# Plain fp32 operands on TensorE, every fourth input product on GpSimd, and the Newton step on GpSimd, in a selective-scan kernel

## The chip, the cores and the metric

The kernel runs on one core of one Trainium2 chip. The metric is the device time of one execution in microseconds (us), the median of several. The engines are named as in the profile: PE is TensorE (matmuls; PEld is its weight load), DVE is VectorE, ACT is ScalarE, POOL is GpSimd, SP is SyncE, whose queue issues all DMAs here. Each engine takes its instructions in the order in which they were written, and engines wait for one another on semaphores.

## What is computed

For each of 8 batches, x is 1024 steps (L) of 128 channels (D). It is layer-normalised; a selective scan with a state of 16 per channel runs over the steps forward and, with other weights, backward; a three-layer network with weights of +1 and -1 makes a gate; the output is x plus the product.

```python
xn = (x - mean) / sqrt(var + 1e-5)                    # over the 128 channels
def selective_scan(x, x_proj_w, dt_proj_w, dt_proj_b, A_log, Dp):
    dbc = einsum('bld,nd->bln', x, x_proj_w)
    delta, Bm, Cm = split(dbc, [32, 48])              # 32, 16 and 16 columns
    delta = softplus(delta @ dt_proj_w.T + dt_proj_b)
    deltaA = exp(delta[..., None] * -exp(A_log))
    BX = delta[..., None] * Bm[:, :, None, :] * x[..., None]
    h[t] = deltaA[t] * h[t-1] + BX[t]                 # over the 1024 steps
    return einsum('blds,bls->bld', h, Cm) + Dp * x
s = selective_scan(xn, ...) + reverse(selective_scan(reverse(xn), ...))
g = silu(s2 * relu(s1 * relu(s0 * [xn, -xn] @ w0) * 2 @ w1) * 2 @ w2)   # 256-512-512-128
out = x + s * g
```

## The kernel before

**Units.** The 128 channels of one direction are cut into 16 groups of 8 channels; 8 channels times 16 states fill the 128 partitions. A unit is one group in one direction: 1024 steps on 128 partitions. A batch has 32 units (0 to 15 forward, 16 to 31 backward). For a unit, u = delta * xn has to be replicated from 8 rows to 128 partitions (TensorE, `replicate_u`, L803, a matmul with the 0/1 matrix `spread`, two halves of 512 steps into the two PSUM banks of `u_rep`); VectorE multiplies it by B (`input_term`, L676, the input product, into one of NH = 4 buffers of `h`); ScalarE makes the decay exp(delta*A) of each half in PSUM (`decay_half`, L451) from delta rows that a DMA has replicated (`spread_delta`, L306, 512 KB for each unit); VectorE scans the two halves (`scan`, L695); GpSimd multiplies the states by C (`times_C`, L401); TensorE sums the states of four units at a time into `y` (`sum_states`, L813).

**The order.** Each engine has a function `units` that walks s from 9 to 40 (units 32 to 40 are units 0 to 8 of the next batch), in an opening section, a loop of seven bodies and a closing section. In unit s VectorE does the input product of s, the second half's scan of unit s-1, the first half's scan of unit s, and then what the table `AT` places there. TensorE does `replicate_u(s)`, in every fourth unit the sums, and then the background steps that the list `body` places in unit s: the projections for delta, B and C (L845), the network's layers (net0 L847, net1 L854, net2 L861), and the transposes of xn and of the result (L840, L868). ScalarE does the decay of the second half of s-1 and of the first half of s, then evacuates the background's results, then what `AT` places there. `u_rep` has one buffer: `replicate_u(s+1)` waits for the input product of s (`bx_ready`), and the input product of s+1 waits for `replicate_u(s+1)` (`u_rep_ready`). Two work banks take the background in turn.

**High and low parts.** Matmuls of u and of net1 take fp32r operands (one instruction each; a plain fp32 matmul is two instructions in the trace). So that nothing is lost, u is split: ScalarE rounds it to `u_hi` (L523), VectorE makes `u_lo` = u - `u_hi` (`low_u`, L667), and four DMAs stack 64 rows of each on 128 partitions (`u_stack`, L290). The hidden layer is split the same way: ScalarE writes it twice (L477 and L478), GpSimd (L386) and VectorE (L701) form the low parts, and net1 is two matmuls, high and low, for each pair of tiles.

**Layer norm of the next batch.** In unit 9 VectorE takes the statistics (L575), in 11 aggregates them (L580), in unit 12 ScalarE forms a rough 1/sqrt(var+eps) (L493, L495), in unit 13 VectorE does one Newton step in four small instructions (`inverse`, L586 to L595), in unit 14 ScalarE normalises x (`normalise`, L501, eight instructions), and in unit 17 TensorE transposes. Silu, with two table loads, stands in ScalarE's unit 30 (L487, L488). The softplus has a VectorE step (`log1p`, L656) between ScalarE's and GpSimd's (L380, L392), and `delta_times_x` (L662) makes u on VectorE in units 26 and 9.

Of the kernel before, what the change touches and what calls it, by code (L numbers as in the profile page):

```python
# [26 lines left out]
def build_scan_and_gate(nc, x, x_proj, dt_proj, dt_bias, A_log, D_skip, k0, k1, k2, scales, out):  # L45
# [14 lines left out]
    NH = 4  # L60
# [3 lines left out]
    GPSIMD_TILES = (3, 2)  # L64
    LEAD = 9
    assert D == P and F == BANK and HALVES == 2 and GROUPS == 16
    assert NB > 2 and UNITS % NCG == 0 and UNITS % NH == 0

    def group(k):

        return PER_Q * (k % QUADS) + k // QUADS

# [19 lines left out]
        u_1=9, statistics=9, high_u_1=10, low_u_1=11, aggregate=11, rough_rstd=12,  # L92
        inverse=13, normalise=14, low_h1_half1_gpsimd=15, low_h1_half1_vector=18, exp_0=19, small_0=20, log_0=22,
        log1p_0=23, softplus_0=23, u_0=26, high_u_0=28, low_u_0=28, silu=30,
        low_h1_half0_gpsimd=U, low_h1_half0_vector=U + 2, exp_1=U + 3, small_1=U + 3, log_1=U + 5, log1p_1=U + 6,
# [8 lines left out]
    with ExitStack() as ctx:  # L104
# [8 lines left out]
        spread = sb("spread", [P, GROUPS // 2, P], F32R)  # L113
# [4 lines left out]
        w1 = sb("w1", [P, FM, F], F32R)  # L118
# [15 lines left out]
        eps = sb("eps", [P, 1])  # L134

# [6 lines left out]
        newton = sb("newton", [P, TILES])  # L142
        rstd = sb("rstd", [P, TILES])
        shift = sb("shift", [P, TILES])
        h1_lo = sb("h1_lo", [P, FM, BANK], F32R)
        h1_hi = sb("h1_hi", [P, FM, BANK], F32R)
        hidden = sb("hidden", [P, FM, BANK])
# [8 lines left out]
        u_hi = sb("u_hi", [D, L], F32R)  # L156
        u_lo = sb("u_lo", [D, L], F32R)

        stack = [sb(f"u_stack{d}", [P, 2, L], F32R) for d in range(2)]
# [23 lines left out]
        spread_zero = sem("spread_zero")  # L183
# [5 lines left out]
        const_ready = sem("const_ready")  # L189
# [19 lines left out]
        u_hi_ready = sem("u_hi_ready")  # L209
        u_lo_ready = sem("u_lo_ready")  # L210
        u_stacked = sem("u_stacked")
# [5 lines left out]
        h1_lo_ready = [sem("h1_lo_ready_pool"), sem("h1_lo_ready_dve")]  # L217
# [5 lines left out]
        bx_ready = sem("bx_ready")  # L223
        scanned = [sem(f"scanned{n}") for n in range(HALVES)]
# [51 lines left out]
        def _(sp):  # L276
# [8 lines left out]
            def stack_u(b, d):  # L285

                for place, part, ready in ((0, u_hi, u_hi_ready), (P // 2, u_lo, u_lo_ready)):
                    after(sp, ready, 2 * b + d + 1)
                    for t in range(2):
                        sp.dma_start(stack[d][place:place + P // 2, t, :].bitcast(F32),  # L290
                                     part[t * P // 2:(t + 1) * P // 2, :].bitcast(F32)).then_inc(u_stacked, 16)
# [38 lines left out]
            def units(i, now=True, following=True, more=True):  # L330
                for s in range(LEAD, UNITS + LEAD):
                    m = s + AHEAD
                    if (now and m < UNITS) or (following and m >= UNITS):
                        spread_delta(*((i, m) if m < UNITS else (i + 1, m - UNITS)))
                    if s == AT["u_1"] and now:
                        store_delta(i, 1)
                    if s == AT["low_u_1"] + 1 and now:
                        stack_u(i, 1)
                    if s == AT["low_u_1"] + 2 and now:
                        load_residual(i)  # L340
# [4 lines left out]
                    if s == AT["low_u_0"] + 1 and following:  # L345
                        stack_u(i + 1, 0)
# [12 lines left out]
        def _(pool):  # L359
# [5 lines left out]
            flat = ch[:, 0, :]  # L365
            pool.memset(flat, 0.0).then_inc(spread_zero, 1)
            for n in range(2):
                pool.wait_ge(spread_zero, n + 1)
                pool.affine_select(out=flat.rearrange("p (g s c) -> p g s c", g=GROUPS // 2, s=S),
                                   in_=flat.rearrange("p (g s c) -> p g s c", g=GROUPS // 2, s=S),  # L370
                                   compare_op=ALU.not_equal, fill=1.0, base=-n * P // 2,
                                   pattern=[[-CH, GROUPS // 2], [0, S], [-1, CH]],
                                   channel_multiplier=1).then_inc(spread_built if n else spread_zero, 1)

            pool.memset(gather[:], 0.0).then_inc(gather_zero, 1)

# [5 lines left out]
            def low_h1(b, half):  # L382

                tiles = slice(0, GPSIMD_TILES[half])
                after(pool, h1_ready, FM * (HALVES * b + half) + GPSIMD_TILES[half])
                pool.tensor_tensor(h1_lo[:, tiles, :], hidden[:, tiles, :], h1_hi[:, tiles, :].bitcast(F32),  # L386
                                   ALU.subtract).then_inc(h1_lo_ready[0], 1)

            def softplus(b, d):

                after(pool, log1p_ready, 2 * b + d + 1)
                pool.tensor_tensor(delta[:], delta[:], pos[:], ALU.add).then_inc(delta_ready, 1)  # L392

# [10 lines left out]
            def units(i, first, last, now=True, following=True):  # L404
                for s in range(first, last):
                    if (now and s <= UNITS) or (following and s > UNITS):
                        times_C(*((i, s - 1) if s <= UNITS else (i + 1, s - 1 - UNITS)))
                    if s == AT["small_0"] and following and now:
                        small_log1p(2 * (i + 1))
                    if s == AT["low_h1_half1_gpsimd"] and now:  # L410
                        low_h1(i, 1)
# [511 lines left out]
```

## Time and profile before

| | before |
|---|---|
| median of 3 runs | 1129.58 us (1127.55 to 1129.96) |
| the profiled execution | 1127.47 us, of which the core's span is 1125.5 us |
| busy: DVE / PE / POOL / ACT | 1067.0 / 766.8 / 729.4 / 671.6 us |
| mean granted clock of PE | 0.858 of full speed |
| DMA | 172.6 MB on one queue, 60.6% of the 16 engines' time |

A busy share is an average over the span. How an engine stands to the others is read from its waits and, unit by unit, from the timeline. In the timeline the listed durations of neighbouring instructions overlap a little: what an instruction costs in a chain is the step from its start to the next one's start.

### The profile page before, as it was taken

How to read it: one execution, taken by the hardware profiler on the slowest of the kernel's cores; microseconds unless marked ns; L12 is line 12 of the kernel's file. 1: busy time of each engine (PE TensorE's matmuls, PEld its weight loads, DVE VectorE, ACT ScalarE, POOL GpSimd, SP SyncE). 2: the span in 40 equal slices, each digit the busy share in tenths (PEclk: the TensorE clock that was granted, in tenths of full speed). 3: DMA queues.
4: the chain of work that ended last, by engine and by line, in shares of the span. 5: the costliest groups of instructions: out<-in, count | busy, mean ns of one | idle time of the engine just before them, and what ended most of it. 6: DMA issues, size and time to landing. Idle time of an engine off the chain costs nothing.

```text
span 1125.5 us, 11446 instructions
## 1 busy us (share of the span) xinstructions
PE 766.8 (68%) x2666; PEld 355.1 (32%) x2666; DVE 1067.0 (95%) x1046; ACT 671.6 (60%) x1031; POOL 729.4 (65%) x312
## 2 busy tenths in 40 slices
PE   4676677666667676767767676667667776776574
PEld 2332333323233242323324233242333323233141
DVE  5699999999999999999999999999999999999995
ACT  4656667475665756556575575746657466664543
POOL 2476758567585675757767576765758667585674
PEclk9789988879898788888888898888988879898787
DMA  2857576666646766576475764756656675656651
GB/s 58 203 138 183 150 166 151 158 169 166 156 120 184 166 165 149 133 191 155 136 168 163 168 153 121 181 164 162 168 138 164 157 171 125 164 147 168 169 150 38
DMA packets 72239, 172.73 MB, mean 153 GB/s; under 512 B 7808, under 2 KB 33312, under 8 KB 72224
## 3 DMA queue, kind: packets, MB, share of 16 engines
q1 hardware_dynamic: 72224, 172.57, 60.6%
q8 instruction: 5, 0.08, 0.0%
q14 instruction: 10, 0.08, 0.0%
HBM read 143.18 MB, written 12.58 MB: 138 GB/s over the span
## 4 chain that ended last, share of the span: by engine, by line
issue 40%; DVE 30%; PE 13%; POOL 11%; ACT 3%; DVEq 1%; DMA 1%; POOLq 0%; SPq 0%; ACTq 0%
DVE h L695 16%; POOL ch L401 10%; DVE h L676 9%; PE u_rep L803 4%; PE y L813 4%; PE work L845 2%; PE work L854 1%; PE work L847 1%; DVE stats L575 1%; DVEq L42 1%; DVE pos L662 1%; ACT decay L451 1%; DVE newton L586 1%; DVE x_res L712 1%; DMA d_rep<-delta_rows 1%
## 5 line engine op out<-in xcount | busy, mean ns | idle before, releaser
L401 POOL TENSOR_TENSOR ch<-h,C_rep 128x1024 f32<-128x1024 f32 x256 | 608.8, 2381 | 339.7 <-DVE h L695 338.7
L695 DVE TENSOR_TENSOR_SCAN h<-decay,h 128x512 f32<-128x512 f32 x512 | 610.6, 1232 | 17.8 <-ACT decay L451 17.5
L451 ACT ACTIVATE decay<-d_rep,neg_A 128x512 f32<-128x512 f32 x512 | 350.0, 691 | 347.2 <-DVE h L695 339.9
L803 PE MATMUL u_rep<-u_stack,spread 128*128 128x512 f32 x512 | 230.2, 535 | 320.1 <-DVE h L676 316.3
L676 DVE TENSOR_TENSOR h<-u_rep,B_rep 128x1024 f32<-128x1024 f32 x256 | 307.5, 1201 | 14.6 <-PE u_rep L803 13.0
L803 PEld LDWEIGHTS u_rep<-u_stack,spread 128*128 128x128 f32 x512 | 94.6, 218 | 490.1 <-DVE h L676 465.0
L813 PE MATMUL y<-ch,gather 128*32 128x512 f32 x1024 | 160.1, 755 | 6.5 <-POOL ch L401 6.5
L854 PE MATMUL work<-h_hi,w 128*128 128x512 f32 x256 | 115.6, 452 | 5.4 <-DVE h_lo L701 5.4
L854 PE MATMUL work<-h_lo,w 128*128 128x512 f32 x256 | 108.6, 424 | 0.0
L847 PE MATMUL work<-xnT,w 128*128 128x512 f32 x128 | 75.8, 678 | 3.6 <-ACT C_rep L475 1.9
L861 PE MATMUL work<-hidden,w 128*128 128x512 f32 x128 | 69.7, 672 | 0.0
L386 POOL TENSOR_TENSOR h_lo<-hidden,h_hi 128x1536 fp32r<-128x1536 f32 (+1 forms) x16 | 46.5, 2907 | 26.8 <-ACT h_hi L478 26.8
L854 PEld LDWEIGHTS work<-h_hi,w 128*128 128x128 f32 x256 | 53.8, 210 | 27.7 <-issue 14.7
L813 PEld LDWEIGHTS y<-ch,gather 128*32 128x32 f32 x1024 | 31.1, 127 | 91.8 <-issue 80.3
L854 PEld LDWEIGHTS work<-h_lo,w 128*128 128x128 f32 x256 | 53.4, 209 | 15.8 <-issue 3.3
L477 ACT ACTIVATE hidden<-work,s_net 128x512 f32<-128x512 f32 x64 | 43.3, 677 | 24.9 <-PE work L847 24.6
L480 ACT ACTIVATE hidden<-work,s_net 128x512 f32<-128x512 f32 x64 | 41.7, 675 | 16.0 <-PE work L854 15.8
L392 POOL TENSOR_TENSOR delta<-delta,pos 128x1024 f32<-128x1024 f32 x15 | 35.4, 2357 | 17.4 <-DVE delta L656 17.4
L845 PE MATMUL work<-xnT,w_delta 128*128 128x512 f32 x64 | 45.7, 854 | 0.8 <-ACT xnT L460 0.8
L478 ACT ACTIVATE h_hi<-work,s_net 128x512 fp32r<-128x512 f32 x64 | 43.5, 680 | 0.0
L845 PE MATMUL work<-xnT,w_C 128*128 128x512 f32 x64 | 41.3, 781 | 1.5 <-ACT B_rep L472 1.5
L845 PE MATMUL work<-xnT,w_B 128*128 128x512 f32 x64 | 39.3, 722 | 0.4 <-ACT pos L468 0.4
(81 smaller groups left out, 621.4 us busy)
## 6 DMA issues: line engine op xcount, KB each, us to landing
d_rep<-delta_rows SPq DMA_DIRECT2D x256, 512.0 KB, 4.6
delta_rows<-delta SPq DMA_DIRECT2D x16, 512.0 KB, 5.7
u_stack<-u_hi SPq DMA_DIRECT2D x32, 256.0 KB, 5.9
u_stack<-u_lo SPq DMA_DIRECT2D x32, 256.0 KB, 4.1
x_in<-in_x SPq DMA_DIRECT2D x8, 512.0 KB, 5.4
x_res<-in_x SPq DMA_DIRECT2D x8, 512.0 KB, 5.6
out<-x_res SPq DMA_DIRECT2D x16, 256.0 KB, 2.4
ch<-in_k SPq DMA_DIRECT2D x1, 256.0 KB, 3.1
```

The costliest lines, as they stand in the source:

```text
L386: pool.tensor_tensor(h1_lo[:, tiles, :], hidden[:, tiles, :], h1_hi[:, tiles, :].bitcast(F32), ALU.subtract).then_inc(h1_lo_ready[0], 1)
L401: pool.tensor_tensor(ch[:, s % NCG, :], h[:, s % NH, :], C_rep[s // GROUPS][:], ALU.mult)\
L451: act.activation(decay[:, k, :], d_rep[:, s % ND, steps(s, k)[1]], ACT.Exp, scale=neg_A[:, s // GROUPS, g:g + 1])\
L478: act.activation(h1_hi[:, arg, :], src[:], ACT.Relu, scale=s_net[:, 0:1]).then_inc(h1_ready, 1)
L676: dve.tensor_tensor(h[:, s % NH, :], u_rep[:], B_rep[s // GROUPS][:], ALU.mult).then_inc(bx_ready, 1)
L695: dve.tensor_tensor_scan(into, a, into, initial, ALU.mult, ALU.add).then_inc(scanned[k], 1)
L803: last = pe.matmul(u_rep[:, cols(half)], sel, stack[d][:, t, cols(half)], start=True, stop=True)
L813: last = pe.matmul(y[q * Q:(q + 1) * Q, cols(half)], gather[:, (s % GROUPS) // QUADS, :], ch[:, (s - QUADS + 1 + q) % NCG, cols(half)], st ...
L845: last = pe.matmul(dst[:], w[:, arg, :], xnT[:, cols(half)], start=True, stop=True)
L847: last = pe.matmul(dst[:], w0[:, arg * P:(arg + 1) * P], xnT[:, cols(half)], start=True, stop=True)
L854: last = pe.matmul(dst[:], w1[:, t, arg * P:(arg + 1) * P], part[:, t, :], start=(t == 0 and part is h1_hi), stop=(t == FM - 1 and part is ...
L861: last = pe.matmul(dst[:], w2[:, t, :], hidden[:, t, :], start=(t == 0), stop=(t == FM - 1))
```

## The change

- TensorE's operands are plain fp32. `u_hi`, `u_lo`, `u_stack` and their DMAs go; `replicate_u` multiplies 32 rows of `u` by 32 rows of `spread` (32 contracted rows instead of 128). The hidden layer is kept once (`h1`), and net1 is one fp32 matmul where there were two fp32r ones. The low parts on VectorE and GpSimd, and ScalarE's second copies, go.
- In every fourth unit (s % 4 == 3) TensorE and VectorE leave out the replication and the input product. Instead 32 rows of u are stored to DRAM (`store_u`), a DMA of 512 KB replicates 8 of them onto 128 partitions (`spread_u`, issued five units ahead, two buffers), and GpSimd forms the product (`input_term` there, three units ahead, right behind that unit's `times_C`).
- The Newton step moves to GpSimd (five small instructions, each waiting for the one before), in unit 13 behind `times_C(12)`; ScalarE prepares -0.5*(var+eps) and -mean in two small instructions.
- `h` has 8 buffers instead of 4.

In the diff, `inverse` and the `input_term` that is shown are GpSimd's; VectorE's `input_term` stays for the other units.

```diff
-    NH = 4
+    NH = 8
+    NU = 2
+    U_AHEAD = 5
+    SHARE = 4
+    BX_AHEAD = 3
+    def on_gpsimd(s):
+        return s % SHARE == SHARE - 1
...
-            def stack_u(b, d):
...
+            def store_u(b, d):
+                after(sp, u_ready, 2 * b + d + 1)
+                sp.dma_start(u_rows[d], u[P - P // QUADS:P, d, :]).then_inc(u_stored, 16)
+            def spread_u(b, s):
...
+                if r == 0:
+                    after(sp, u_stored, 16 * (2 * b + d + 1))
+                else:
+                    after(sp, bx_gpsimd_ready, n - NU + (2 if r == PER_Q - 1 else 1))
+                slot = s // SHARE % NU
+                sp.dma_start(u_sb[:, slot, :],
+                             u_rows[d, r * CH:(r + 1) * CH, :].unsqueeze(0).to_broadcast([S, CH, L]))\
+                    .then_inc(u_sb_loaded[slot], 16)
...
+            def inverse(b):
+                after(pool, rough_ready, b + 1)
+                pool.tensor_tensor(square[:], rough[:], rough[:], ALU.mult).then_inc(newton_step, 1)
+                after(pool, newton_step, 5 * b + 1)
+                pool.tensor_tensor(square[:], square[:], half_var[:], ALU.mult).then_inc(newton_step, 1)
...
+            def input_term(b, s):
+                after(pool, u_sb_loaded[s // SHARE % NU], 16 * (UNITS // SHARE // NU * b + s // SHARE // NU + 1))
...
+                pool.tensor_tensor(h[:, s % NH, :], u_sb[:, s // SHARE % NU, :], B_rep[s // GROUPS][:], ALU.mult)\
+                    .then_inc(bx_gpsimd_ready, 1)
...
                     if (now and s <= UNITS) or (following and s > UNITS):
                         times_C(*((i, s - 1) if s <= UNITS else (i + 1, s - 1 - UNITS)))
+                    m = s + BX_AHEAD
+                    if on_gpsimd(m) and ((now and m < UNITS) or (following and m >= UNITS)):
+                        input_term(*((i, m) if m < UNITS else (i + 1, m - UNITS)))
+                    if s == AT["inverse"] and following:
+                        inverse(i + 1)
...
-                    act.activation(hidden[:, arg, :], src[:], ACT.Relu, scale=s_net[:, 0:1])
-                    act.activation(h1_hi[:, arg, :], src[:], ACT.Relu, scale=s_net[:, 0:1]).then_inc(h1_ready, 1)
+                    act.activation(h1[:, arg, :], src[:], ACT.Relu, scale=s_net[:, 0:1]).then_inc(h1_ready, 1)
...
-                after(act, newton_step, 4 * (b + 1))
+                after(act, newton_step, 5 * (b + 1))
...
-                after(pe, bx_ready, n)
+                after(pe, bx_ready, by_vector(b, s))
                 for half in range(HALVES):
-                    last = pe.matmul(u_rep[:, cols(half)], sel, stack[d][:, t, cols(half)],
+                    last = pe.matmul(u_rep[:, cols(half)], spread[rows, g % PER_Q, :], u[rows, d, cols(half)],
                                      start=True, stop=True)
...
-                    for part in (h1_hi, h1_lo):
-                        last = pe.matmul(dst[:], w1[:, t, arg * P:(arg + 1) * P], part[:, t, :],
-                                         start=(t == 0 and part is h1_hi), stop=(t == FM - 1 and part is h1_lo))
+                    last = pe.matmul(dst[:], w1[:, t, arg * P:(arg + 1) * P], h1[:, t, :],
+                                     start=(t == 0), stop=(t == FM - 1))
```

## Rows read from the trace of the kernel before

**Rows 1.** The page: each engine's busy time, share of the span, instructions.
```profile
PE 766.8 (68%) x2666; PEld 355.1 (32%) x2666; DVE 1067.0 (95%) x1046; ACT 671.6 (60%) x1031; POOL 729.4 (65%) x312
```

**Rows 2.** Waits on VectorE over the span: us in total, times, longest.
```profile
DVE h L695 <- ACT decay L451: 17.5, 15, 1.9
DVE h L676 <- PE u_rep L803: 13.0, 6, 7.0
```

**Rows 3.** Stretches: us; PE, PEld, DVE, ACT, POOL busy (count); granted clock, DMA.
```profile
379.66:516.06 136.40, 95.19 (x334) 44.57 (x332) 132.31 (x128) 83.85 (x130) 91.10 (x39) 0.85 0.63 158
409.76:414.19 4.43, 4.43 (x10) 3.51 (x11) 4.43 (x4) 1.38 (x2) 3.60 (x2) 0.50 0.25 68
```

**Rows 4.** Timeline of VectorE: start, us, line, operation; units 17 and 18, then seven bodies' ends.
```profile
379.66 1.20 DVE L676 TENSOR_TENSOR h<-u_rep,B_rep 128x1024 f32<-128x1024 f32 x1
380.77 2.39 DVE L695 TENSOR_TENSOR_SCAN h<-decay,h 128x512 f32<-128x512 f32 x2
383.08 1.20 DVE L676 TENSOR_TENSOR h<-u_rep,B_rep 128x1024 f32<-128x1024 f32 x1
...
73.22 1.19 DVE L676 TENSOR_TENSOR h<-u_rep,B_rep 128x1024 f32<-128x1024 f32 x1
...
1022.75 1.19 DVE L676 TENSOR_TENSOR h<-u_rep,B_rep 128x1024 f32<-128x1024 f32 x1
```

**Rows 5.** Groups of instructions by line: busy us, mean ns of one, idle before.
```profile
L667 DVE TENSOR_TENSOR u_lo<-pos,u_hi 128x1024 fp32r<-128x1024 f32 x16 | 34.7, 2171 | 1.1 <-ACT u_hi L523 1.1
L701 DVE TENSOR_TENSOR h_lo<-hidden,h_hi 128x1024 fp32r<-128x1024 f32 x8 | 20.0, 2504 | 0.0
L701 DVE TENSOR_TENSOR h_lo<-hidden,h_hi 128x512 fp32r<-128x512 f32 x8 | 7.9, 990 | 0.0
L401 POOL TENSOR_TENSOR ch<-h,C_rep 128x1024 f32<-128x1024 f32 x256 | 608.8, 2381 | 339.7 <-DVE h L695 338.7
```

**Rows 6.** Timeline of VectorE: the Newton step in unit 13, up to the next product.
```profile
501.93 1.48 DVE L586 SCALAR_TENSOR_TENSOR newton<-moments,rough 128x8 f32<-128x8 f32 x1
...
504.01 1.23 DVE L676 TENSOR_TENSOR h<-u_rep,B_rep 128x1024 f32<-128x1024 f32 x1
```

**Rows 7.** Timeline of TensorE: replication at full clock, then net2 and net0 in fp32.
```profile
380.91 0.74 PE L803 MATMUL u_rep<-u_stack,spread 128*128 128x512 f32 x2 [1.10 <-DVE h L676]
...
426.89 1.88 PE L861 MATMUL work<-hidden,w 128*128 128x512 f32 x4
428.60 1.02 PE L847 MATMUL work<-xnT,w 128*128 128x512 f32 x2
```

**Rows 8.** Timeline of TensorE: net1 in fp32r; replication followed by the sums.
```profile
404.45 0.39 PE L854 MATMUL work<-h_hi,w 128*128 128x512 f32 x1
404.68 0.40 PE L854 MATMUL work<-h_lo,w 128*128 128x512 f32 x1
...
450.79 0.73 PE L803 MATMUL u_rep<-u_stack,spread 128*128 128x512 f32 x2 [0.97 <-DVE h L676]
451.45 1.92 PE L813 MATMUL y<-ch,gather 128*32 128x512 f32 x16
```

**Rows 9.** Timeline of TensorE: two replications behind idle time, at full and half clock.
```profile
390.20 0.73 PE L803 MATMUL u_rep<-u_stack,spread 128*128 128x512 f32 x2 [2.70 <-DVE h L676]
...
409.76 1.22 PE L803 MATMUL u_rep<-u_stack,spread 128*128 128x512 f32 x2 [2.82 <-DVE h L676]
```

**Rows 10.** Timeline of ScalarE: normalise in unit 14 and the decays behind it.
```profile
504.05 3.19 ACT L501 ACTIVATE x_in<-x_in,shift,rstd 128x128 f32<-128x128 f32 x8
507.14 1.29 ACT L451 ACTIVATE decay<-d_rep,neg_A 128x512 f32<-128x512 f32 x2
```

**Rows 11.** Timeline of VectorE: the scan that waits behind silu in unit 31.
```profile
440.38 2.40 DVE L695 TENSOR_TENSOR_SCAN h<-decay,h 128x512 f32<-128x512 f32 x2 [1.87 <-ACT decay L451]
```

**Rows 12.** Timeline of GpSimd: a small instruction behind its predecessor, at the start.
```profile
1.19 0.29 POOL L362 TENSOR_SCALAR_AFFINE_SELECT ident<-ident 128x128 f32<-128x128 f32 x1 [0.24 <-POOL ident L360]
```

**Rows 13.** The page: DMA issues, KB each, median us from issue to landing.
```profile
d_rep<-delta_rows SPq DMA_DIRECT2D x256, 512.0 KB, 4.6
```

More of the change, by code:

```diff
@@ L155, in build_scan_and_gate @@
         pos = sb("pos", [D, L])
-        u_hi = sb("u_hi", [D, L], F32R)
-        u_lo = sb("u_lo", [D, L], F32R)
-        stack = [sb(f"u_stack{d}", [P, 2, L], F32R) for d in range(2)]
+        u = sb("u", [D, 2, L])
+        u_rows = nc.dram_tensor("u_rows", [2, P // QUADS, L], F32).ap()
+        u_sb = sb("u_sb", [P, NU, L])
         B_rep = [sb(f"B_rep{d}", [P, L]) for d in range(2)]
@@ L283, in load_residual @@
                 sp.dma_start(x_res[:], x[b].rearrange("(j p) d -> p j d", p=P)).then_inc(moved, 16)
-            def stack_u(b, d):
[L287 to L291, printed above, removed]
+            def store_u(b, d):
+                after(sp, u_ready, 2 * b + d + 1)
+                sp.dma_start(u_rows[d], u[P - P // QUADS:P, d, :]).then_inc(u_stored, 16)
+            def spread_u(b, s):
+                n = by_gpsimd(b, s)
+                d, r = s // GROUPS, s % GROUPS // QUADS
+                if r == 0:
[6 more added lines that the diff above has]
+                    .then_inc(u_sb_loaded[slot], 16)
             def store_delta(b, d):
@@ L462, in evacuate @@
                     phase = 2 * b + arg
[L464 to L465 removed]
+                    after(act, delta_ready, phase)
                     after(act, small_ready, phase)
@@ L547, in units @@
                             finish_constants()
-                    if s == AT["high_u_0"] and following:
-                        high_u(2 * (i + 1))
                     if s == AT["exp_1"] and following:
@@ L553, in units @@
                         log_of(i + 1, 1)
-                    if s == AT["high_u_1"] and now:
-                        high_u(2 * i + 1)
             units(-1, opening, LEAD, UNITS + LEAD, now=False)
@@ L688, in scan @@
                 if k == 0:
-                    after(dve, bx_ready, n + 1)
+                    if on_gpsimd(s):
+                        after(dve, bx_gpsimd_ready, by_gpsimd(b, s) + 1)
+                    else:
+                        after(dve, bx_ready, by_vector(b, s) + 1)
                     initial = 0.0
@@ L720, in units @@
                         after(dve, xn_ready, i + 1)
-                    if (now and s < UNITS) or (following and s >= UNITS):
+                    if not on_gpsimd(s) and ((now and s < UNITS) or (following and s >= UNITS)):
                         input_term(*((i, s) if s < UNITS else (i + 1, s - UNITS)))
@@ L732, in units @@
                             prepare_projections()
-                    if s == AT["inverse"] and following:
-                        inverse(i + 1)
-                        if not now:
-                            normalise_first()
-                            finish_weights()
+                    if s == AT["inverse"] and not now:
+                        normalise_first()
+                        finish_weights()
                     if s == AT["log1p_0"] and following:
@@ L754, in units @@
                         delta_times_x(i, 1)
-                    if s == AT["low_u_1"] and now:
-                        low_u(2 * i + 1)
                     if s == AT["gate_y"] and now:
@@ L860, in background @@
                         after(pe, h2_ready, FM * (HALVES * b + half + 1))
-                    last = pe.matmul(dst[:], w2[:, t, :], hidden[:, t, :], start=(t == 0), stop=(t == FM - 1))
+                    last = pe.matmul(dst[:], w2[:, t, :], h2[:, t, :], start=(t == 0), stop=(t == FM - 1))
                     if t < FM - 1:
@@ L872, in units @@
                 for s in range(first, last):
-                    if (now and s < UNITS) or (following and s >= UNITS):
+                    if not on_gpsimd(s) and ((now and s < UNITS) or (following and s >= UNITS)):
                         replicate_u(*((i, s) if s < UNITS else (i + 1, s - UNITS)))
```

151 lines of the change are left out of this document (60 added, 91 removed).

## The prediction

> **What bounds the kernel now.** I read the busy shares first: VectorE is busy 95% of the span, no other engine over 68% [rows 1]. A share is no proof, so the waits on VectorE come next: over the whole span it waits 17.5 us for ScalarE's decay and 13.0 us for the replicated u [rows 2], 7 us of it once at the start. Then a loop body by itself: 132.3 of 136.4 us are VectorE's work, TensorE has 95.2, GpSimd 91.1, ScalarE 83.9 [rows 3]. The seven bodies run from 73.22 to 1022.75, 949.5 us or 135.6 each; the opening takes 73.2 us and the closing 102.7 [rows 4]. So in every stage VectorE's instructions, one behind the other, are the time, and a microsecond taken from them is a microsecond only until another engine is late. The timeline gives the rhythm: a unit is 3.42 us, 1.11 for the input product and 2.31 for two scans [rows 4].
>
> **What leaves VectorE.** Per body: 8 products of 1.11, 8.9 us; the low parts of u, 34.7/8 = 4.3; those of the hidden layer, (20.0+7.9)/8 = 3.5 [rows 5]; the Newton step, 504.01 - 501.93 = 2.1 [rows 6]. Together 18.8 of some 132.1, so 113.3 us of work would be left. Seven times 18.8 is 132 us, were nothing else late.
>
> **TensorE's handshake.** u_rep has one buffer, so the replication has to fit between the end of one product (379.66+1.20 = 380.86) and the start of the next (383.08): 2.22 us [rows 4]. Now it starts 0.05 after the product and takes 0.74 for two fp32r matmuls [rows 7], of which each advances by 0.23 [rows 8], so 0.27 are fixed. In fp32 a matmul is two instructions; four of them advance 428.60 - 426.89 = 1.71 [rows 7]. The new replication is 0.05 + 1.71 + 0.27, with a little more for two weight loads 2.1 us. No row shows 512 columns with 32 contracted rows. The bounds are 0.74 (nothing dearer than now) and twice the columns' time at half clock, 3.8; I take 2.1, since its columns are those of the fp32 matmul of the row beside it. So it just fits, if TensorE is free when the product ends. The 1.2 us that are left in a unit must take the background, which starts some 0.3 us before the product does. Going from 128 output columns to 32 shows a small price: the sums start 0.66 behind a replication, where 0.57 would follow from the same row's columns and fixed part [rows 8]; I add 0.09 once. A unit with background of b us then delays the next product by b - 1.6.
>
> net1 grows too: high and low advance 0.47 together [rows 8], one fp32 matmul 0.855 [rows 7]. With 0.855 for each matmul in the list of background steps the overruns are: unit 37 (five matmuls, 4.28) 2.7; units 21 and 25 (four) 1.8 each; unit 29 (three) 1.0. Where the next unit is GpSimd's, TensorE has 2.3 us more and pays 1.92 for the sums [rows 8]: units 34 with 35 0.8, units 10 with 11 0.6, unit 24 0.7 (it starts early behind log1p). Units 12, 20, 36 (two matmuls) 0.1 each. Sum 9.7 us a body. The bounds are 0, if these fall on the waits below, and 16 (first rival).
>
> The Trainium skill, "TensorEngine Tiling (Array Packing)", Key Properties, says that changing the tiling mode, not just the tile, drains TensorE. The 0.09 us is what this trace shows of it for columns; with a full drain the result would be that of the first rival.
>
> **ScalarE's waits.** Without the product in units 15, 19 and 31 the decay of the unit before is wanted 1.1 us earlier. The Newton step is the worst place. Count from the start of the product of unit 12: its scan of unit 11 ends at 2.3; GpSimd multiplies unit 11 by C until 4.7 (2.38 each [rows 5]), forms the product of unit 15 until 7.0, multiplies unit 12 until 9.4, and only then does five small instructions. A small one takes 0.29 behind a wait of 0.24 [rows 12]; for 8 instead of 128 elements I take 0.35 for both, 1.8 in all (from 1.0 to 2.7), so 11.2. Normalise takes 507.14 - 504.05 = 3.1, the decay behind it 0.7 [rows 10]: 15.0. VectorE wants that decay after three units, at 10.3. Wait: 4.7 us, where there is none now. Queued behind ScalarE's wait are the decays of units 14 and 15, and VectorE behind these. Silu makes VectorE wait 1.87 in unit 31 now [rows 11]; the product that covers 1.1 goes, a copy of 0.6 before silu goes too: 2.4. The delta steps of units 18 and 34: 0.3 each. Sum 7.7 a body, from 4 to 10.
>
> **The clock.** Behind 2.70 us of idle time the replication ran in 0.73, behind 2.82 in 1.22 [rows 9], and that stretch had a granted clock of 0.50, which is 1.2 GHz [rows 3]. In the two long waits on ScalarE TensorE would have nothing for 5.6 and 4.3 us (it finishes its background, and u_rep is taken). The replication behind each takes 3.8 instead of 2.1: 1.65 us beyond the gap, 3.3 a body. Elsewhere TensorE is busier than now, and I expect 2.4 GHz.
>
> **What lies beside other work.** ScalarE's second copies and `u_hi` cost VectorE nothing now; two small instructions more there neither. GpSimd would have 40 products and multiplications of 2.38, four softplus steps of about the same, and the Newton step: 107 us of a body of 134; if the body came down to 107 that cover would be gone. DMA: 64 loads of 512 KB (33.5 MB) and 2 MB of stores come, 16.8 MB of stacks go, so 172.6 MB become 191 and the 60.6% some 70%. On SP's queue the new loads stand ahead of later loads of delta rows; these are asked for about three units (10 us) ahead and land in 4.6 [rows 13], so 0; without that cover, about 2 us for each of 8 loads. The last load of a direction waits for the product of four units before, which costs the next delta load one unit of its lead.
>
> **The sum.** A body: 113.3 + 9.7 + 7.7 + 3.3 = 134.0 us against 135.6, so 1.6 less, 11.4 over seven. Opening: 4.2 us of work go (two products, a low part), 3.5 of overruns come (units 34 to 37): 0.7 less. Closing: 11.6 go (six products, two low parts), some 9 of overruns and waits come, over those of now: 2.6 less. Together 14.7. The profiled span is 1125.5 and its execution 1127.5; after, 1110.8 and 1112.8. The median of the runs before is 2.1 us above the profiled execution, so the forecast is 1129.6 - 14.7 = 1115 us.
>
> **Rivals.** *Slower: the change of tiling empties the array.* Place: entering and leaving each replication. Price: the fixed 0.27 plus 0.09, twice, instead of 0.09 once, so 0.6 more in each of 11 overrunning pairs of a body; 6.7 a body, 47 in the loop, 4 at the end: 1166 us. It decides from 14.7/77 = 0.19 us a pair. For it: an operand of 32 rows among matmuls of 128; against: the 0.09 of rows 8. *Slower: the clock stays as it is.* The mean granted clock of a body is 0.85 [rows 3], so some 28% of the time is at half clock. If 28% of the 24 replications ran there, 6.7 instead of 2, each 1.65 dearer: 7.8 a body, 1170 us. Against it: TensorE would idle less. *Much faster: the waits fall on each other.* While VectorE waits for ScalarE, TensorE gets ahead. If that takes half of its overruns and the clock never falls, a body is 8.1 shorter: 1058 us. The Trainium skill, "TensorE: Matmul & The Clock Gate", Part 1, says that the default state is throttled and that activity releases it; by that a busier TensorE loses less than now. *No effect that can be seen.* The overruns take just what VectorE loses: 1130 us. That GpSimd's products come too late is not a case of its own: each is formed about three units before its scan.
>
> **How the numbers follow.** The forecast is a small difference of large terms (18.8 off, 20.7 back), so its sign is weakly held. What a measurement of this kernel tells from no change is 0.2%, 2.3 us. Chances: forecast, a time between 1095 and 1127, 0.38; much faster, below 1095, 0.15; no effect 0.08; tiling 0.22; clock 0.17. So faster 0.53, same 0.08, slower 0.39. The forecast's own range is 1095 to 1127; the range that should hold 8 in 10 reaches into the cases of both signs, from 1070 to 1165.
>
> **What would show it.** VectorE's busy time near 930 us instead of 1067, its waits up from some 45 to some 180 us, mostly for u_rep and decay; four instructions of the replication in 1.71 us; the longest wait for a decay near 4.7 us in unit 15, once a body; products following each other by 3.42 us wherever a unit has at most one matmul in the background. The forecast is wrong if products without background follow by 3.8 or more (tiling), if replications of 3.4 us stand elsewhere than behind the two long waits (clock), or if VectorE is still busy 90% (waits that fall together).

## The result, and the profile after

The changed kernel takes 1238.4 us (median of 4, 1235.4 to 1242.1) where the kernel before takes 1129.4: a ratio of 1.097, with a 95% interval from 1.093 to 1.101. The forecast was 1115 and its range ended at 1165. The profiled execution is 1242.1 us with a span of 1240.3. Times here and below are medians of a kernel's fast runs; of all the runs, two of the ten of one kernel, the one with 128 rows and the Newton step on VectorE, were over 1.5% above its fastest and are left out.

The page of the changed kernel: busy time, share and instructions by engine, and the chain that ended last by engine.

```profile
PE 1113.0 (90%) x2922; PEld 383.5 (31%) x2922; DVE 935.9 (75%) x920; ACT 622.2 (50%) x966; POOL 830.8 (67%) x402
...
PE 52%; issue 20%; DVE 10%; POOL 9%; ACT 6%; DMA 1%; POOLq 1%; DVEq 0%; SPq 0%; ACTq 0%
```

VectorE's work fell by 131 us [rows 1], close to the 930 us that the prediction named. TensorE's rose by 346 us, and TensorE is now half of the chain (52%). The waits on VectorE (us in total, times, longest), which answer to [rows 2]:

```profile
DVE h L670 <- PE u_rep L779: 181.0, 120, 4.7
DVE h L692 <- ACT decay L473: 95.9, 39, 4.0
```

So 131 us of work were exchanged for some 246 us more of these two waits. One loop body, from the scan behind the longest wait to the same scan a batch later, and three stretches of it (us; PE, PEld, DVE, ACT, POOL busy; granted clock, DMA share, GB/s), which answer to [rows 3]:

```profile
558.89:709.13 150.24, 137.70 (x364) 47.36 (x364) 115.58 (x111) 77.81 (x122) 103.66 (x49) 0.88 0.63 159
562.46:575.48 13.02, 13.02 (x20) 5.06 (x21) 9.30 (x8) 5.36 (x9) 8.24 (x5) 0.50 0.65 158
577.33:630.00 52.67, 49.95 (x146) 17.31 (x142) 43.71 (x36) 29.71 (x43) 39.60 (x17) 1.00 0.69 172
633.12:646.25 13.13, 13.13 (x15) 3.99 (x15) 9.30 (x8) 4.62 (x7) 8.17 (x5) 0.50 0.65 156
```

This body takes 150.24 us where 134.0 were forecast (the others, from this scan to the next, 150.2 to 154.1). Twice in it TensorE works at half clock (0.50, 1.2 GHz) for 13 us without any idle time. TensorE's timeline over the first of these stretches and a little of the full clock behind it (start, us, line, operation, idle time before and its releaser):

```profile
562.46 3.77 PE L779 MATMUL u_rep<-u,spread 32*128 32x512 f32 x4 [4.14 <-DVE h L670]
566.16 1.97 PE L816 MATMUL work<-ident,x_in 128*128 128x128 f32 x8
568.06 3.78 PE L779 MATMUL u_rep<-u,spread 32*128 32x512 f32 x4
571.77 3.78 PE L821 MATMUL work<-xnT,w_delta 128*128 128x512 f32 x4
575.48 1.92 PE L789 MATMUL y<-ch,gather 128*32 128x512 f32 x16
577.33 1.98 PE L779 MATMUL u_rep<-u,spread 32*128 32x512 f32 x4
579.24 1.98 PE L821 MATMUL work<-xnT,w_B 128*128 128x512 f32 x4
581.16 1.98 PE L779 MATMUL u_rep<-u,spread 32*128 32x512 f32 x4
```

The forecast had the first line: a replication at half clock behind the wait on ScalarE. It did not have the next three. The clock stays low through the transposes, a second replication and the delta projection. Over the whole span 39 of the 192 replications ran at half clock, in whole or in part, five in each body.

There is not more half clock than before. The mean granted clock is 0.870 for 0.858, in a body 0.88 for 0.85 [rows 3], which makes some 320 us at half clock in either span (0.142/0.5 of 1125.5 us, 0.130/0.5 of 1240.3). What is new is what it costs. A stretch of the kernel before, where the order is nearly the same (replication, net0, replication, delta projection; its window, then two lines of its TensorE):

```profile
172.33:180.35 8.02, 7.53 (x11) 3.50 (x12) 8.02 (x8) 5.28 (x8) 6.95 (x4) 0.50 0.73 175
```
```profile
172.33 1.22 PE L803 MATMUL u_rep<-u_stack,spread 128*128 128x512 f32 x2 [4.65 <-DVE h L676]
...
176.77 3.62 PE L845 MATMUL work<-xnT,w_delta 128*128 128x512 f32 x4
```

The clock is low for 8 us there too, and VectorE has work all the time: its products start at 171.07, 174.50 and 177.92, 3.4 us apart. An fp32r replication takes 1.22 us at half clock and fits between two products; the fp32 one takes 3.77, and the products of the changed kernel wait.

What VectorE waited for in this body, the longer waits from its timeline:

```profile
566.27 1.23 DVE L670 TENSOR_TENSOR h<-u_rep,B_rep 128x1024 f32<-128x1024 f32 x1 [1.56 <-PE u_rep L779]
571.88 1.22 DVE L670 TENSOR_TENSOR h<-u_rep,B_rep 128x1024 f32<-128x1024 f32 x1 [2.08 <-PE u_rep L779]
577.47 2.40 DVE L692 TENSOR_TENSOR_SCAN h<-decay,h 128x512 f32<-128x512 f32 x2 [2.06 <-ACT decay L473]
...
588.71 1.23 DVE L670 TENSOR_TENSOR h<-u_rep,B_rep 128x1024 f32<-128x1024 f32 x1 [2.01 <-PE u_rep L779]
...
629.55 2.40 DVE L692 TENSOR_TENSOR_SCAN h<-decay,h 128x512 f32<-128x512 f32 x2 [2.71 <-ACT decay L473]
...
637.02 1.23 DVE L670 TENSOR_TENSOR h<-u_rep,B_rep 128x1024 f32<-128x1024 f32 x1 [1.65 <-PE u_rep L779]
642.73 1.23 DVE L670 TENSOR_TENSOR h<-u_rep,B_rep 128x1024 f32<-128x1024 f32 x1 [2.18 <-PE u_rep L779]
648.24 2.40 DVE L692 TENSOR_TENSOR_SCAN h<-decay,h 128x512 f32<-128x512 f32 x2 [1.97 <-ACT decay L473]
653.40 1.23 DVE L670 TENSOR_TENSOR h<-u_rep,B_rep 128x1024 f32<-128x1024 f32 x1 [1.65 <-PE u_rep L779]
...
677.99 1.23 DVE L670 TENSOR_TENSOR h<-u_rep,B_rep 128x1024 f32<-128x1024 f32 x1 [1.49 <-PE u_rep L779]
690.25 2.40 DVE L692 TENSOR_TENSOR_SCAN h<-decay,h 128x512 f32<-128x512 f32 x2 [2.34 <-ACT decay L473]
...
709.13 2.40 DVE L692 TENSOR_TENSOR_SCAN h<-decay,h 128x512 f32<-128x512 f32 x2 [3.81 <-ACT decay L473]
```

With eight more that are not shown (0.97, 2.01, 1.03, 0.29 and 2.87 behind the background of units 24, 25, 29, 36 and 37; 0.21, 1.37 and 0.29 behind that of units 9, 11 and 12) the waits of the body add up to 34.55 us, and 115.58 + 34.55 = 150.13 is the body. Sorted by the terms of the forecast:

| term, us a body | forecast | measured | which waits |
|---|---|---|---|
| VectorE's work | 113.3 | 115.6 | |
| waits in and right behind half-clock stretches | 4.7 | 14.6 | 566.27, 571.88, 577.47; 637.02 to 653.40; 677.99 |
| overruns of the background at full clock | 8.2 | 9.2 | behind units 21 (588.71), 24, 25, 29, 36, 37 |
| Newton with normalise, and silu | 7.1 | 6.5 | 709.13, 629.55 |
| units 9 to 13 | 0.7 | 4.2 | 690.25 and three short ones |
| sum | 134.0 | 150.1 | |

In the forecast's column the 4.7 are the clock's 3.3, the two delta steps (0.6), and units 34 with 35 (0.8), which now stand right behind such a stretch. This row has 9.9 of the 16.1 us by which the body is longer than forecast.

### The profile page after: what moved, and what is told of

It is laid out like the page before. It is cut to its first block, busy times and chain, and to the rows that moved or that the text cites. A ratio compares the mean times of both kernels' runs of the same rounds, so it can differ in the third digit from the quotient of the medians.

```text
span 1240.3 us, 12030 instructions
## 1 busy us (share of the span) xinstructions
PE 1113.0 (90%) x2922; PEld 383.5 (31%) x2922; DVE 935.9 (75%) x920; ACT 622.2 (50%) x966; POOL 830.8 (67%) x402
## 4 chain that ended last, share of the span: by engine, by line
PE 52%; issue 20%; DVE 10%; POOL 9%; ACT 6%; DMA 1%; POOLq 1%; DVEq 0%; SPq 0%; ACTq 0%
PE u_rep L779 23%; PE work L828 13%; PE work L821 7%; POOL ch L425 6%; DVE h L692 6%; PE y L789 4%; DVE h L670 3%; PE work L823 2%; ACT decay L473 2%; POOL h L415 2%; ACT x_in L523 2%; PE work L835 1%; PE work L816 1%; PE y L798 1%; ACT L508 1%
## 5 line engine op out<-in xcount | busy, mean ns | idle before, releaser
L779 PE MATMUL u_rep<-u,spread 32*128 32x512 f32 x768 | 447.9, 708 | 98.2 <-DVE h L670 98.2
L670 DVE TENSOR_TENSOR h<-u_rep,B_rep 128x1024 f32<-128x1024 f32 x192 | 233.4, 1216 | 182.5 <-PE u_rep L779 181.0
L779 PEld LDWEIGHTS u_rep<-u,spread 32*128 32x128 f32 x768 | 145.2, 209 | 368.7 <-issue 206.1
L828 PE MATMUL work<-h,w 128*128 128x512 f32 x512 | 253.8, 639 | 0.0
L415 POOL TENSOR_TENSOR h<-u_sb,B_rep 128x1024 f32<-128x1024 f32 x64 | 150.6, 2353 | 26.3 <-DMA u_sb<-u_rows 26.3
L828 PEld LDWEIGHTS work<-h,w 128*128 128x128 f32 x512 | 98.0, 202 | 156.9 <-issue 147.7
L789 PE MATMUL y<-ch,gather 128*32 128x512 f32 x1024 | 130.2, 628 | 8.8 <-POOL ch L425 8.8
L500 ACT ACTIVATE h<-work,s_net 128x512 f32<-128x512 f32 x64 | 44.0, 687 | 170.6 <-PE work L828 170.5
L835 PE MATMUL work<-h,w 128*128 128x512 f32 x128 | 67.7, 654 | 0.0
L498 ACT ACTIVATE h<-work,s_net 128x512 f32<-128x512 f32 x64 | 43.5, 680 | 36.2 <-PE work L823 35.5
L821 PE MATMUL work<-xnT,w_delta 128*128 128x512 f32 x64 | 60.1, 1095 | 0.8 <-ACT xnT L482 0.8
L655 DVE SCALAR_TENSOR_TENSOR delta<-delta,small 128x1024 f32<-128x1024 f32 x16 | 39.3, 2456 | 0.7 <-ACT delta L539 0.7
L835 PEld LDWEIGHTS work<-h,w 128*128 128x128 f32 x128 | 22.6, 197 | 42.1 <-issue 42.1
L402 POOL TENSOR_TENSOR small<-small,ez 128x1024 f32<-128x1024 f32 x15 | 35.3, 2351 | 0.0
```

The source lines that it names most:

```text
L415: pool.tensor_tensor(h[:, s % NH, :], u_sb[:, s // SHARE % NU, :], B_rep[s // GROUPS][:], ALU.mult)\
L500: act.activation(h2[:, arg, :], src[:], ACT.Relu, scale=s_net[:, 1:2]).then_inc(h2_ready, 1)
L670: dve.tensor_tensor(h[:, s % NH, :], u_rep[:], B_rep[s // GROUPS][:], ALU.mult).then_inc(bx_ready, 1)
L779: last = pe.matmul(u_rep[:, cols(half)], spread[rows, g % PER_Q, :], u[rows, d, cols(half)], start=True, stop=True)
L789: last = pe.matmul(y[q * Q:(q + 1) * Q, cols(half)], gather[:, (s % GROUPS) // QUADS, :], ch[:, (s - QUADS + 1 + q) % NCG, cols(half)], st ...
L821: last = pe.matmul(dst[:], w[:, arg, :], xnT[:, cols(half)], start=True, stop=True)
```

## The experiments

The theory after the first look (A): replications over 32 rows leave TensorE at half clock for much longer than replications over 128 rows do, so that each long idle time costs a stretch and not one replication. The rivals: changing between 32 and 128 rows is dear at any clock (B), or the Newton step's place is the cause, as it makes the longest idle time (C).

**All 128 rows.** The replication contracts all 128 rows of u with a selection matrix in which eight rows hold ones and 120 only zeros. TensorE's instructions, their columns and the results are the same.

```diff
+        wide = sb("wide", [P, GROUPS, P])
...
-                    last = pe.matmul(u_rep[:, cols(half)], spread[rows, g % PER_Q, :], u[rows, d, cols(half)],
+                    last = pe.matmul(u_rep[:, cols(half)], wide[:, g, :], u[:, d, cols(half)],
                                      start=True, stop=True)
```

> Edit: every replication is an fp32 matmul over all 128 rows of u (the 0/1 matrix is padded with zeros); nothing else changes, the columns streamed are the same. Theory A (32-row matmuls do not bring the clock back): the two stretches of 13 us at half clock in a body shrink to about 5 us, some 9 us a body; and the 0.2 us for each way in and out of the 32-row arrangement goes, some 4 us a body: about 1238 - 13*7.5 = 1140 us. Theory B (only the change of arrangement costs): 1205 us, the half-clock stretches stay at 13 us. Theory C (both are beside the point, ScalarE's wait for the Newton step is what costs): 1230 us or more.

Measured: 1127.3 us, 0.999 of the kernel before (0.997 to 1.001); 111 us less than the changed kernel, with the same number of TensorE's instructions, and 13 us less than theory A had expected. A body of it (the profiled execution, 1121.8 us, is the fastest of ten), its one long half-clock stretch, and TensorE's timeline there and in a stretch of full clock:

```profile
507.48:643.32 135.84, 120.92 (x364) 48.15 (x364) 116.57 (x111) 77.90 (x122) 103.86 (x49) 0.95 0.71 176
511.04:516.32 5.28, 5.28 (x12) 3.10 (x13) 3.71 (x4) 2.08 (x4) 4.21 (x3) 0.50 0.71 196
```
```profile
511.04 3.78 PE L788 MATMUL u_rep<-u,wide 128*128 128x512 f32 x4 [5.14 <-DVE h L678]
514.61 1.91 PE L828 MATMUL work<-ident,x_in 128*128 128x128 f32 x8
516.32 2.11 PE L788 MATMUL u_rep<-u,wide 128*128 128x512 f32 x4
518.27 1.88 PE L833 MATMUL work<-xnT,w_delta 128*128 128x512 f32 x4
...
527.75 3.60 PE L840 MATMUL work<-h,w 128*128 128x512 f32 x8
531.19 1.88 PE L788 MATMUL u_rep<-u,wide 128*128 128x512 f32 x4
532.90 2.31 PE L840 MATMUL work<-h,w 128*128 128x512 f32 x5
```

The idle time before is longer (5.14 for 4.14 us), and the clock falls here too. But the second replication and the delta projection run at full clock again: the stretch ends after 5.3 us and not after 13. This body has 116.57 us of work and 135.84 - 116.57 = 19.3 us besides; the forecast had 113.3 and 20.7. The rows also give the price of changing the number of rows. Between neighbours of 128 rows a replication at full clock takes 532.90 - 531.19 = 1.71 us; the one over 32 rows takes 579.24 - 577.33 = 1.91, and the four matmuls between two of them 1.92, where the same four take 1.71 [rows 7]. That is 0.2 on each side of the change.

**128 rows where the clock is low.** Only units 1, 2, 9, 17 and 18, the five of a body that run at half clock, contract 128 rows; the other 19 keep 32.

```diff
+                    if s in (1, 2, 9, 17, 18):
+                        last = pe.matmul(u_rep[:, cols(half)], wide[:, g, :], u[:, d, cols(half)],
```

> Edit: only the replications of units 1, 2, 9, 17 and 18, which come behind idle stretches of TensorE, run over 128 rows; the other 19 of a body keep 32 rows. Theory A: the half-clock stretches shrink to about 5 us, 9 us a body less: about 1170 us. Theory B: 5 of 24 changes of arrangement go, about 1230 us, stretches stay at 13 us. Theory C: 1238 us.

Measured: 1158.6 us, 1.027 of before (1.025 to 1.029), 11 below theory A's figure. So five replications of 24 give back 80 of the 111 us. The 31 us that separate this kernel from the one with 128 rows everywhere go with the 19 others, 31/152 = 0.2 us for each of 152 in the span. An overrun at full clock grows by 0.4, the two sides together (behind units 21 and 37 VectorE waits 1.89 and 2.87 us here, 1.50 and 2.48 there), and VectorE waits for nine of the 19 in a body. The clock has little part in the 31 us, as 21 replications are slow here and 20 there, but the mean granted clock does differ, 0.930 for 0.958. B holds for most of that part. At the same rate the change of rows has some 8 of the 80, and about 70 are left for the clock.

**64 and 96 rows.** The same kernel with 64 rows of a zero-padded matrix, then with the first 96 rows (the units that VectorE forms all have their rows there).

```diff
-                rows = slice(g // PER_Q * Q, (g // PER_Q + 1) * Q)
+                rows = slice(g // (GROUPS // 2) * P // 2, (g // (GROUPS // 2) + 1) * P // 2)
...
+                    last = pe.matmul(u_rep[:, cols(half)], wide[:P - Q, g, :], u[:P - Q, d, cols(half)],
```

The first two lines are of the kernel with 64 rows, the last is of that with 96.

> The changed kernel with every replication over 64 rows of u and of a zero-padded selection matrix, instead of 32. Theory A (the number of rows sets whether TensorE's clock comes back behind an idle time): stretches at a granted clock of 0.50 between the 5.5 us of 128 rows and the 13 us of 32, and a time between 1140 and 1220 us. Theory B (only 128 rows against fewer counts, through the change of arrangement): stretches of 13 us as with 32 rows, 1225 to 1245 us.

> The changed kernel with every replication over the first 96 rows of u and of the selection matrix (those of every unit that VectorE forms lie there), instead of 32. Theory A (the clock and the step between arrangements hang on whether the matmul takes the array as one, not on how many rows hold data): as with 128 rows, 1120 to 1135 us, half-clock stretches of 5 to 6 us behind the decay wait of unit 15. Theory B (the time hangs on the number of rows that work): between the two, 1150 to 1210 us, with half-clock stretches between 5.5 and 13 us.

Measured: 1238.6 us with 64 rows (1.096 to 1.099 of before), 1137.0 with 96 (1.006 to 1.009). The same place of the body, first with 64 rows, then with 96:

```profile
562.80 3.78 PE L788 MATMUL u_rep<-u,wide 64*128 64x512 f32 x4 [4.17 <-DVE h L679]
566.51 1.97 PE L825 MATMUL work<-ident,x_in 128*128 128x128 f32 x8
568.41 3.78 PE L788 MATMUL u_rep<-u,wide 64*128 64x512 f32 x4
572.12 3.77 PE L830 MATMUL work<-xnT,w_delta 128*128 128x512 f32 x4
575.82 1.92 PE L798 MATMUL y<-ch,gather 128*32 128x512 f32 x16
```
```profile
518.62 3.78 PE L788 MATMUL u_rep<-u,wide 96*128 96x512 f32 x4 [5.13 <-DVE h L678]
522.20 1.91 PE L828 MATMUL work<-ident,x_in 128*128 128x128 f32 x8
523.90 2.41 PE L788 MATMUL u_rep<-u,wide 96*128 96x512 f32 x4
```

Sixty-four rows are the same as 32, to 0.3 us in the time and in every step of the stretch (13.0 us). Ninety-six are nearly the same as 128. With 64 rows theory A's range fails and B's holds; with 96 A's is missed by 2 us and B's by 13. So it is not the number of rows in proportion: there is a step between 64 and 96. The Trainium skill, "TensorEngine Tiling (Array Packing)", Available Configurations, lists tilings of the array's rows for 64 and for 32 and none for 96, and the step falls there. The 10 us between 96 and 128 rows (29 slow replications in the span for 20) show that the rows count for a little too; why wasn't tried.

**The Newton step back on VectorE,** with 32 rows, and then with 128. `inverse` is VectorE's, as in the kernel before; all else is the changed kernel, or the one with 128 rows.

```diff
-                pool.tensor_tensor(square[:], rough[:], rough[:], ALU.mult).then_inc(newton_step, 1)
...
+                dve.scalar_tensor_tensor(out=newton[:], in0=moments[:, :, 1], scalar=EPS, in1=rough[:],
+                                         op0=ALU.add, op1=ALU.mult).then_inc(newton_step, 1)
```

> Edit: the Newton step alone goes back to VectorE (four instructions in unit 13), the rest of the change stays. Theory C: ScalarE's wait of 3.8 us a body in unit 15 goes, VectorE's work grows by 2.1, and with the idle stretch of TensorE the half clock behind it goes too (1.6 + 2.2 + 2.0 us): about 7.6 us a body, 1185 us. Theory A, if the idle stretch stays long enough for the clock to fall: only 1.7 us a body, 1226 us.

> The changed kernel with every replication over 128 rows, and the Newton step back on VectorE. Theory A: with the clock held by 128 rows, the 4.2 us wait for a decay in unit 15 goes and 2.9 us of VectorE's work come: 1110 to 1125 us. Rival: as with 32 rows, where moving the Newton step back cost 17 us because an idle time of 3 us then led to half clock: above 1127 us.

Measured: 1255.2 us with 32 rows (1.109 to 1.114), so slower than the change by 17 us, and 1119.3 with 128 (0.988 to 0.996; the profiled execution, 1109.4, is one of the fastest). With 32 rows both theories' figures, 1185 and 1226, were missed. Theory C falls: the wait for a decay in unit 15 goes from 3.81 to 0.28 us, and the time rises. The two kernels differ in the rows alone, and their timelines of TensorE at this place compare most directly; 32 rows, then 128:

```profile
567.45 3.43 PE L780 MATMUL u_rep<-u,spread 32*128 32x512 f32 x4 [3.07 <-DVE h L669]
570.81 1.97 PE L817 MATMUL work<-ident,x_in 128*128 128x128 f32 x8
572.71 3.78 PE L780 MATMUL u_rep<-u,spread 32*128 32x512 f32 x4
576.42 3.78 PE L822 MATMUL work<-xnT,w_delta 128*128 128x512 f32 x4
```
```profile
504.46 3.48 PE L789 MATMUL u_rep<-u,wide 128*128 128x512 f32 x4 [3.26 <-DVE h L677]
507.79 1.04 PE L829 MATMUL work<-ident,x_in 128*128 128x128 f32 x8
```

Behind an idle time of three microseconds the clock falls in both. With 128 rows it is full again at the transposes (1.04 for 1.97 us); with 32 rows the same replication leads to three more operations at half speed. The step on VectorE costs 2.9 us and saved 3.5 of waiting, but with 32 rows the idle time of 3.07 still starts the stretch, and in unit 29 another one appears (a replication of 3.26 behind 1.86 us idle).

**Without GpSimd's products.** All 32 products of a batch stay with VectorE and TensorE.

```diff
-        return s % SHARE == SHARE - 1
+        return False
```

> Edit: the share of GpSimd is undone, VectorE and TensorE make all 32 products of a batch (no second load of u); plain fp32 and the Newton step on GpSimd stay. If TensorE bounds the changed kernel, 8 replications of 1.9 us more a body come on top, less what its idle stretches take up: 1290 to 1320 us. If the missing cover of the product in front of ScalarE's waits is what costs, the kernel gets faster than 1238 us.

Measured: 1352.0 us (1.197 to 1.201), TensorE busy 1269.9 us of a span of 1356.7; 32 us above the range that was expected for a kernel bound by TensorE. The products on GpSimd are worth 114 us in the changed kernel, in which they spare TensorE eight replications of 32: VectorE's waits for u rise to 296.5 us without them, and those for a decay fall to 26.0.

**The other way round: the kernel before, with single parts of the change.** First GpSimd's products alone, with the high and low parts, the fp32r matmuls and VectorE's Newton step of before. Then net1 in plain fp32 besides.

```diff
+    NU = 2
+    U_AHEAD = 5
+    SHARE = 4
+    BX_AHEAD = 3
...
+            def input_term(b, s):
+                after(pool, u_sb_loaded[s // SHARE % NU], 16 * (UNITS // SHARE // NU * b + s // SHARE // NU + 1))
```
```diff
-                    for part in (h1_hi, h1_lo):
-                        last = pe.matmul(dst[:], w1[:, t, arg * P:(arg + 1) * P], part[:, t, :],
...
+                    last = pe.matmul(dst[:], w1[:, t, arg * P:(arg + 1) * P], h1[:, t, :],
```

> The kernel before, with GpSimd forming the product of every fourth unit as in the change, and nothing else of the change: high and low parts, fp32r matmuls and the Newton step on VectorE stay, and h keeps 4 buffers. Theory A (the change lost its gain on TensorE alone, through fp32 replications of 32 rows): here VectorE's 8.9 us a body are saved and TensorE has a replication of 0.74 us, so 7 x 8.9 = 62 us in the loop and some 9 at its ends go, less the decay waits, which grow by some 3 us a body: 1075 to 1090 us, and waits for u_rep stay below 25 us. Theory B (GpSimd's products slow VectorE or its waits, by the shared access to SBUF): 1110 to 1130 us, VectorE's busy time above 1005 us. Theory C (the change's slowness sits in GpSimd's products coming late): above 1130, with waits of VectorE for GpSimd's h.

> As the previous kernel, and net1 in plain fp32 besides (one matmul of full 128 rows, no high and low part of h1); only the replication of u keeps its fp32r high and low parts. Theory A: VectorE loses another 3.5 us a body, and the longer net1 (0.855 for 0.47 a matmul) fits behind a replication of 0.74, because 2.6 us are left in a unit: units 21, 25 and 37 overrun by some 1 us each: 1060 to 1085 us. Theory D (net1 in fp32 is what delays the products of the changed kernel): 1110 us or more, with waits for u_rep of over 60 us.

Measured: 1074.5 us (0.951 to 0.954 of before), and 1067.1 (0.944 to 0.948). Both beat both kernels. The first lies 0.5 us below theory A's range, though its VectorE is busy 1007.6 us, over the 1005 that theory B named (the Newton step there takes 3.2 us for 2.1, see the last section); the second lies in A's range. The second one's page and its waits for u:

```profile
PE 806.5 (76%) x2538; PEld 331.1 (31%) x2538; DVE 985.1 (92%) x966; ACT 635.8 (60%) x967; POOL 847.0 (80%) x360
...
DVE h L729 <- PE u_rep L854: 13.3, 11, 6.5
```

VectorE is the bound again (92%), and it waits 13.3 us for u, of which 6.5 are one wait. Its loop body is 128.1 us (the last Newton instruction stands at 98.14 and, six bodies on, at 866.79). So GpSimd's products and net1 in fp32 bring some 62 us: VectorE's work falls by 82 us of the 99 that the prediction's subtraction has for them (8.9 + 3.5 a body). The large losses are in the replication of u. The runs make a ladder, each kernel with one thing more than the one above it, but for the fourth, in which the low part of u goes from VectorE and `h` gets its 8 buffers as well:

| replication of u | net1 | products on GpSimd | Newton step | us |
|---|---|---|---|---|
| fp32r, 128 rows | fp32r | none | VectorE | 1129 |
| fp32r, 128 rows | fp32r | every fourth | VectorE | 1074 |
| fp32r, 128 rows | fp32 | every fourth | VectorE | 1067 |
| fp32, 128 rows | fp32 | every fourth | VectorE | 1119 |
| fp32, 128 rows | fp32 | every fourth | GpSimd | 1127 |
| fp32, 32 rows (the change) | fp32 | every fourth | GpSimd | 1238 |

The largest steps are the two of the replication: 52 us for fp32 at 128 rows, though VectorE has less to do there, and 111 for 32 rows. The step of 8 us between them is small beside these two kernels' own scatter (1109 to 1126, and 1122 to 1131), though their intervals against before don't overlap.

## Why the prediction was wrong

**What leaves VectorE: right.** 18.8 us a body were to leave and 113.3 to stay; 115.6 stayed. Most of the 2.3 are broken overlaps: a product that starts behind a wait is followed after 1.14 us and not 1.11 [rows 4], and the scans before a wait last their listed 2.39 and not 2.31: 0.11 for each of 20 waits.

**TensorE's handshake: right in kind, its last term mis-sized.** At full clock products follow by 3.45 us with one matmul in the background (behind unit 13, 698.37 to 701.82 in the trace), and behind unit 20, with two, by 3.42 (579.78 to 583.20). The overruns that were listed measured 9.2 for 8.2. The change of rows was taken as 0.09 once, from a change of columns; it is 0.2 on each side. 0.4 less the 0.09 that was counted is above the 0.19 us a pair from which the first rival was to decide. Its 31 us alone exceed the 14.7 that were to be gained. The row that the 0.09 came from shows 128 rows on both sides, so it could not show this. The Trainium skill, "TensorEngine Tiling (Array Packing)", Key Properties, speaks of a drain there; the trace agrees, with 0.2 us on each side where the rival had 0.36.

**ScalarE's waits: right where they were named.** Newton and normalise 3.8 for 4.7 (the five instructions on GpSimd start 0.28 us after one another, where 0.35 was taken for each; that is 0.4 of the 0.9), silu 2.7 for 2.4. One wait was missed: in unit 11 VectorE waits 2.34 us for a decay, because ScalarE stands at a net1 result whose matmuls TensorE does late in unit 10, behind the third stretch of half clock.

**The clock: wrong, and the step that decided.** "The replication behind each takes 3.8 instead of 2.1: 1.65 us beyond the gap, 3.3 a body" has the right places and the right 3.8, but priced one replication at each. What followed at half clock (transposes, another replication, four matmuls of a projection) was left out, though the rows of before had it: in the 4.43 us at 0.50 of [rows 3] ten instructions run, not one replication, and elsewhere in that trace the clock is low for 8.02 us of such work. It cost VectorE nothing there, because fp32r replications fit between its products at half clock (1.22 us in a gap of 2.22 [rows 4]) and the fp32 ones, with 3.77, don't. "Elsewhere TensorE is busier than now, and I expect 2.4 GHz" was wrong too: TensorE is busy 90% of the span, and it was at half clock while it was busy all the time. The clock and its backlog cost 14.6 us a body where 4.7 stood. Of the signs that the prediction named this rival's came true: replications of 3.6 to 3.8 us stand in five places of a body, not in two. The second rival named the clock and gave 1170: it had more slow replications (28% for 39 of 192, 20%; by the 0.85 of a body it would have been 30%) but again charged each with itself alone. The Trainium skill, "TensorE: Matmul & The Clock Gate", Part 1, says that activity releases the throttle; the stretch of 13.02 us with 13.02 us of TensorE's work at 0.50 doesn't follow from that sentence alone, as TensorE was active all the time.

**What was to be hidden: right.** VectorE never waits for a product of GpSimd's, and GpSimd waits for the replicated u only once, at the start. The queue moves 191.4 MB, as forecast.

**What stays open.** The runs show that the clock returns late behind fp32 replications of 32 or 64 rows and early behind those of 96 or 128. What in these matmuls makes the difference isn't shown, as nothing here varies the rows without the arrangement except 96 against 128. Nor is 128 rows alone enough for an early return: the stretch of 8.02 us in the kernel before has replications of 128 rows, in fp32r. The sum came close where the clock cost about what was assumed: with 128 rows VectorE waits 1.57 and 1.13 us behind the two long idle times, for 1.65 each, and a body measured 135.8 us for 134.0. In part that is luck, as 3.3 us more work stand against 1.4 us less waiting, and the kernel's time, 1127.3 us, is no faster than before and just past the end of the 1095 to 1127 that were forecast.

## What to carry to other kernels

Here a matmul over 32 or 64 rows saved nothing in time against one over 128 with zeros in the weights, and it cost 111 us: 0.2 us at each change of arrangement and a clock that stayed at half for 13 us. When an edit makes an engine idle for some microseconds, price not the next instruction at half clock but all that is queued until the clock is back, and look in the trace for a return behind the same kind of work. The same half clock can be free in one kernel and dear in the next: ask whether the longer instructions still fit between those that wait for them. Test the parts of a change by themselves: two of the four gave some 62 us together, and the replication of u took back more than two and a half times that.

## What the runs showed of the hardware

The clock's late return behind 32 or 64 rows, and the 0.2 us, are told above. Besides, an instruction of VectorE on 8 columns can take as long as one of GpSimd's on 1024. In the kernel with fp32r and net1 in fp32, VectorE's second Newton instruction, the next one, and GpSimd's multiplication at that time:

```profile
479.58 2.28 DVE L642 SCALAR_TENSOR_TENSOR newton<-newton,rough 128x8 f32<-128x8 f32 x1
481.89 0.17 DVE L645 SCALAR_TENSOR_TENSOR rstd<-newton,rough 128x8 f32<-128x8 f32 x1
```
```profile
479.49 2.35 POOL L455 TENSOR_TENSOR ch<-h,C_rep 128x1024 f32<-128x1024 f32 x1
```

It ends within 0.02 us of GpSimd's (481.86 and 481.84), and its neighbour takes 0.17 us: an instruction that reads two SBUF operands there waited out the other engine's. This is so in all seven bodies of each of the five kernels with the Newton step on VectorE: one of the four instructions takes 1.48 to 2.29 us and ends 0.01 to 0.03 us behind GpSimd's. The Newton step on VectorE is thus 0.7 us of work and 1.4 to 2.5 us of this.
